# Normalising the left rows of a routed mixture in batches of four, then two, then one

## The edit

The left blocks are taken in batches of four as long as seven blocks are left over, and these go as 2, 2, 1, 1, 1: batches (37,4), (41,4), (45,4), (49,4), (53,4), (57,2), (59,2), 61, 62, 63 by first block and size. From block 53 on two blocks may be normalised in one turn. The turns of roots and stores follow from that: blocks 37 to 52 are normalised in turns 56 to 71 (54 to 69 before), 53 to 60 in 72, 72, 73, 73, 74, 74, 76, 76 (70 to 77 before), and 61, 62, 63 in 77, 78, 79 (78, 79, 80 before).

```diff
--- before.py
+++ after.py
@@ -81,7 +81,9 @@
 FRONT = LAG
 DW, BATCH = 8, 4
 SIZES = [BATCH] * (FULL // BATCH) + [FULL % BATCH] * (FULL % BATCH > 0)
-SIZES += [2] * (REST // 2) + [1] * (REST % 2)
+LAST = [2, 2, 1, 1, 1]
+SIZES += [BATCH] * ((REST - sum(LAST)) // BATCH) + LAST
+assert sum(SIZES) == NT
 BATCHES = [(sum(SIZES[:m]), size) for m, size in enumerate(SIZES)]
 PLACE = [(m, k) for m, (_, size) in enumerate(BATCHES) for k in range(size)]
 QUICK = FULL
@@ -96,7 +98,7 @@
     turns = []
     for n, (m, _) in enumerate(PLACE):
         soonest = turn_of(sum(BATCHES[m]) - 1) + (2 if n >= QUICK else 3 if n >= FULL else 4)
-        each = 2 if n == QUICK else 1
+        each = 2 if n == QUICK or n >= NT - BATCH - sum(LAST) else 1
         latest = turns[-1] if n else soonest
         turns.append(max(soonest, latest + (turns.count(latest) >= each)))
     return turns
```

## The program it belongs to

```python
def _layernorm(x, axis=-1, eps=1e-05):
    m = jnp.mean(x, axis=axis, keepdims=True)
    v = jnp.var(x, axis=axis, keepdims=True)
    return (x - m) / jnp.sqrt(v + eps)
...
        shared_out = (sh @ sw2 + sb2) / N_SHARED
        h1 = jax.nn.gelu(jnp.einsum('td,edh->teh', flat, rw1) + rb1[None], approximate=False)
        expert_out = jnp.einsum('teh,ehd->ted', h1, rw2) + rb2[None]
        mixed = jnp.einsum('ted,te->td', expert_out, weights)
        return (shared_out + mixed).reshape(b, s, d)
    x = L0_attn_u
    x = _layernorm(x + _L0_attn_ref(x, ...), axis=-1)
    x = _layernorm(x + _L0_ffn_ref(x, ...), axis=-1)
    return x
```

## Where the time went without the edit

| | |
|---|---|
| median of 3 runs | 341.33 us (341.01 to 341.84) |
| the profiled execution | 341.73 us, its span 339.9 us |
| mean granted TensorE clock | 0.991 |
| busy in the span | PE 324.4, PEld 298.4, DVE 259.2, POOL 214.1, ACT 194.0 us |

### Profiler output for the unedited kernel

The page is one execution under the profiler, slowest core; times in us unless marked ns, Lnnn a source line. Parts: engine busy times, 40 slices in busy tenths (PEclk is TensorE's granted clock), DMA queues, the critical chain, the costliest instruction groups (busy, mean ns, idle before and its releaser), DMA issues.

```text
span 339.9 us, 9063 instructions
## 1 busy us (share of the span) xinstructions
PE 324.4 (95%) x2558; PEld 298.4 (88%) x2558; DVE 259.2 (76%) x993; ACT 194.0 (57%) x546; POOL 214.1 (63%) x242
## 2 busy tenths in 40 slices
PE   4999999999999999999999999999999999999990
PEld 3577888899888899899998999999999999999990
DVE  4898998998989899877668666566656645878782
ACT  2223564548565354758455577777785666666650
POOL 3112124666776767267776477787887777677776
PEclk9999999999999999999999999999999999999996
DMA  6939973322221111012289989999863114766311
GB/s 166 313 115 326 317 240 103 119 98 98 81 82 50 51 68 66 3 49 99 101 265 269 303 273 322 305 303 286 259 178 119 53 53 117 190 188 195 97 41 39
DMA packets 42146, 54.38 MB, mean 160 GB/s; under 512 B 5434, under 2 KB 29844, under 8 KB 42100
## 3 DMA queue, kind: packets, MB, share of 16 engines
q1 hardware_dynamic: 35316, 36.80, 37.1%
q0 software_dynamic: 6416, 16.88, 14.1%
q10 hardware_dynamic: 368, 0.13, 0.1%
HBM read 33.28 MB, written 20.50 MB: 158 GB/s over the span
## 4 chain that ended last, share of the span: by engine, by line
PE 86%; DVE 7%; POOL 2%; issue 2%; ACT 1%; DMA 1%; ACTq 0%; POOLq 0%
PE bank L773 21%; PE bank L749 20%; PE bank L609 9%; PE bank L592 8%; PE bank L610 4%; PE bank L513 3%; PE bank L556 3%; PE bank L514 3%; PE bank L529 3%; PE bank L528 3%; PE bank L541 2%; PE bank L504 1%; PE bank L731 1%; DVE scan L1088 1%; DVE st L1109 1%
## 5 line engine op out<-in xcount | busy, mean ns | idle before, releaser
L1017 ACT ACTIVATE hid<-bank,wb 128x128 f32<-128x128 f32 x256 | 73.3, 369 | 24.0 <-PE bank L749 20.4
L773 PE MATMUL bank<-w2all,hid 128*128 (+1 forms) x620 | 82.6, 276 | 0.2
L850 POOL DMA_INDIRECT slot_rows<-pay,sidx x64 | 66.5, 1039 | 20.3 <-issue 18.0
L773 PEld LDWEIGHTS bank<-w2all,hid 128*128 128x128 f32 x620 | 75.5, 192 | 1.5 <-issue 1.3
L872 POOL DMA_INDIRECT out_dram<-pay x64 | 64.3, 1004 | 18.0 <-issue 15.2
L749 PE MATMUL bank<-x1T,wb 128*128 128x128 f32 x512 | 67.8, 275 | 0.0
L749 PEld LDWEIGHTS bank<-x1T,wb 128*128 128x128 f32 x512 | 62.2, 192 | 0.2 <-issue 0.2
L841 POOL TENSOR_TENSOR rstd<-ve,half 128x4 f32<-128x4 f32 x16 | 17.5, 1095 | 59.1 <-DVE nm L1120 59.1
L609 PE MATMUL bank<-s,hsb 128*128 128x128 f32 x256 | 40.1, 279 | 0.0
L1476 DVE SCALAR_TENSOR_TENSOR pay<-bank,pay 128x128 f32<-128x128 f32 (+1 forms) x51 | 17.8, 348 | 24.2 <-PE bank L773 22.3
L609 PEld LDWEIGHTS bank<-s,hsb 128*128 128x128 f32 x256 | 34.9, 191 | 1.2 <-issue 0.3
(11 more groups left out here) (201 smaller groups left out, 618.1 us busy)
## 6 DMA issues: line engine op xcount, KB each, us to landing
wb<-pair_weights SPq DMA_DIRECT2D x64, 258.0 KB, 4.0
pay<-slot_rows SPq DMA_DIRECT2D x37, 136.0 KB, 3.6
xg<-in_L_attn_u_dram SPq DMA_DIRECT2D x16, 256.0 KB, 3.5
pair_weights<-wall SPq DMA_DIRECT2D x2, 903.0 KB, 8.1
pair_weights<-wall SPq DMA_DIRECT2D x2, 774.0 KB, 10.6
pair_weights<-wall SPq DMA_DIRECT2D x2, 645.0 KB, 8.9
pair_weights<-wall SPq DMA_DIRECT2D x2, 516.0 KB, 7.7
wall<-in_L_ffn_rw_dram SPq DMA_DIRECT2D x8, 128.0 KB
```

The lines of the kernel that those rows point to most:

```text
L773: last = mm(ps_y[v][:, k * P:(k + 1) * P], hid[v][:, k, b, :], w, start=b == 0, stop=b == HB - 1)
L850: pool.indirect_dma_start(rows_d, bass.IndirectOffsetOnAxis(ap=sidx[:, t:t + 1], axis=0), row(t).bitcast(I32), None).then_inc(scattered if ...
L1017: last = act.activation(hid[v][:, k, b, :], ps_h[v][k][:, b * P:(b + 1) * P], ACT.Gelu, bias=w[:, HID + b:HID + b + 1])
```

## A guess before measuring

PE bounds the stage up to its last matrix product, with GpSimd nearly as full; then GpSimd's queue ends at 340.5 us instead of 338.2, plus 0.3 for VectorE, written as +2.5 us: 343.8 us, range 342.2 to 345.2.

## On the chip

| | before | after |
|---|---|---|
| median | 341.17 us (6 runs) | 343.75 us (6 runs) |
| profiled execution, span | 341.73, 339.9 us | 343.7, 341.9 us |
| mean granted clock | 0.991 | 0.990 |

What follows compares the result with a forecast made beforehand.

Steps and rivals of the forecast that it cites:

- The saving that bought nothing: Middle of the left blocks: the change halves GpSimd's roots, 1.095 us per four-wide one, but slack there makes this worth nothing.
- The sum: GpSimd after the last four-wide root: twelve stores, eleven gaps and five roots take 18.4 us, ending at 340.5 us, not 338.2.
- the nine: Stores said to be left on GpSimd at the turn after the last batch of four before the change, against twelve after.
- The 0.3 us it added for VectorE waiting on roots: At the end, tight normalisations, two in a turn, may make VectorE wait for roots and add 0.3 us.
- The way to the other side: GpSimd keeps up, block 63's root no longer queues behind two stores, saving about 1.3 us: 340.0 us; chance of faster 0.06.

## Review

### Why the prediction was right, and where it was not

The prediction said that the change makes GpSimd late rather than busy: with batches of four the stores begin two turns later, and the stores then left over run back to back until after TensorE's last product. It gave 343.8 us, +2.5 us; measured were 343.75 us, +2.6 us against 341.17, ratio 1.0075 (1.0055 to 1.0095).

**The cause.** The change is slower because its stores come late and then queue on GpSimd, and this queue sets the end. The first batch of four makes GpSimd wait 4.69 us for the statistics of its fourth block (0.84 us before, for a batch of two). From there the schedule gives one normalisation, and so one store, in a turn of 1.79 us, and the stores never catch up, though GpSimd would have the time: it waits 1.01 us for statistics ahead of the last four-wide root too. At that point twelve stores are left, where there were ten before. Three measurements bear this out, each of the stretch from the start of the last products to the end of the last store, which was 9.23 us before and 11.69 after the change, 2.46 us longer. With just the first of the left batches made of four, and the rest of the kernel as before, it was 2.49 us longer than before. With four of the twelve stores behind the last four-wide root left out of the changed kernel it was 9.17 us. With two normalisations allowed in every turn of the left blocks, the changed kernel got 0.91 us of the 2.46 back.

The batches of four are enough to cause the loss, but they are not the only thing in the change that is. With them taken back to twos and only the new end kept (2, 2, 1, 1, 1 and two normalisations in a turn) the stretch was still 1.80 us longer than before. So taking back all the fours saves only 0.66 us, while a single four without the new end already costs 2.49, and the 2.46 us can't be divided between the two halves of the change. All the fours without the new end were not tried.

**The saving that bought nothing.** The prediction said that fewer, wider roots save GpSimd time only where it has slack. They do save it: 212.2 us of busy time instead of 214.1. Between 285 and 320 us GpSimd is idle for 14.1 us (35 less 20.90) instead of 9.5. Of these 4.6 us more, 2.3 are the saving on roots; the rest is stores put off.

**The sum.** It put the end of the last four-wide root near 322.1 us; it was at 321.57, with the turns of this execution 0.49 us earlier (the last products begin at 328.46 us, not 328.95). It gave 18.4 us from there to the end of the last store; that took 18.58. Its four-wide root was priced at 1.095 us by a root of the first layer norm; this one took 1.04. And its own terms, 340.5 less 338.2 and 0.3 more, come to 2.6 us and not to the 2.5 that it wrote. Counted from equal distance to the last products, 320.53 us after and 321.02 before, both times at a root's start:

| | before, 321.02 to 338.18 | after, 320.53 to 340.15 |
|---|---|---|
| stores | 10, 10.29 us | 12, 12.27 us |
| roots | 5, 3.44 us | 6, 4.19 us |
| between them | 3.43 us | 3.16 us |
| in all | 17.16 us | 19.62 us |

The first stretch begins with this row of the kernel before:

```profile
321.02 0.72 POOL L868 TENSOR_TENSOR rstdb<-veb,half 128x2 f32<-128x2 f32 x1 [0.30 <-DVE veb L1508]
```

Two stores more are 1.98 us, the roots 0.75, and the idle time between them is 0.27 us less, since GpSimd no longer waits for statistics.

**What was off in it.** The prediction set twelve stores left at the last four-wide root against nine in the kernel before. By the trace it is twelve against ten: the store that began at 321.94 us was still to come at that point. The sum didn't use the nine, so the time was not touched. The 0.3 us it added for VectorE waiting on roots are not to be found on the path: VectorE does wait 5.5 us for roots from 316 us on (2.1 before), and the last products take 2.25 us instead of 2.03, but GpSimd has stores to do all the while.

**What it didn't see.** It took the new end for a small cost: it counted the added root and 0.3 us for two normalisations in a turn. Without the batches of four that end alone made the stretch 1.80 us longer, ratio 1.0072 (1.0043 to 1.0102). Of this the two normalisations in a turn cost 1.02 us when tried alone (ratio 1.0024, 1.0008 to 1.0040), and the three single blocks 0.00 us when tried alone (0.9994, 0.9977 to 1.0011); the other 0.8 us came only with both together, and the row that goes with them is a wait of 1.32 us: the root of the first single block stands ahead of the stores of the two blocks before it, and waits for its statistics. The costs don't add up: 2.49 us for one batch of four and 1.80 for the new end, against 2.46 for the whole change. A reading that fits the rows, though no run tries it by itself: where older stores are queued, as behind the batches of four, no store waits for the root just ahead of it (from 299 us on 0.19 to 0.20 us behind each root in the changed kernel, but 0.67 behind three roots with the new end alone). If it holds, the prediction's time came out because the batches of four build the queue that hides the cost of the new end. The prediction didn't work that out, and in this its number had luck.

**The way to the other side.** The prediction's strongest rival was that GpSimd keeps up and the last root is no longer behind two stores, 340.0 us. In the changed kernel the input of the last root is there at 335.51 us (335.36 and 0.15) and the root starts at 337.09: 1.58 us of queueing, the same as the 1.6 us before.

**What the last rows leave out.** The last store's row ends about 1.7 us before the span does (340.15 and 341.9 us), and so it did before the change (338.18 and 339.9). The Trainium skill, Perfetto Trace Analysis, section "DMA Instruction — SWDGE (GPSIMD)", says that a DMA issued by GpSimd ends in the profile when its descriptors are written and not when the data has moved. The traces agree as far as they go: 1.7 to 1.8 us follow the last store's row in each of the eight kernels, so this cancels in every comparison here. What happens in that time they don't show.

### What to carry to other kernels

An engine with slack on average is not free to start late: if the schedule hands it one unit in each step of the stage, a delay at the beginning is carried to the end. Here one batch of four at the beginning put every later store two turns (3.58 us) later in the schedule, and with nothing else changed the end came 2.49 us later. So ask of a wider batch not what it saves in each instruction but when its first result comes out, and whether the schedule lets the follower do two units in a turn afterwards.

Keep one older piece of work between a step and the step that depends on it by way of another engine. With one normalisation in a turn, GpSimd always had the store of an older block to issue while VectorE used the root just made. When two normalisations in a turn were allowed near the end, and nothing else was changed, that older store was gone: each store behind a root waited 0.67 us instead of 0.20, GpSimd's loop over two blocks took 3.72 us where TensorE's took 3.58, and the end came 1.02 us later, although work had been moved earlier.

Two parts of a change can each be enough for most of a loss. Here one batch of four without the new end cost 2.49 us and the new end without any cost 1.80, and only the second run shows how little it helps to take the fours back.

Where the times of single executions scatter by more than the effect, compare a stretch that begins at the same instruction in each trace.

### What the runs showed of the hardware

An indirect store of 128 rows holds GpSimd for 0.95 to 1.10 us, and the next one starts 0.30 us after it even with its data long there; a root behind a store starts 0.01 to 0.08 us after it, mostly 0.02, and a store behind a root after 0.18 to 0.20 us if its data are there. So a root of 0.58 us put between two stores makes a queue only 0.49 us longer (0.02, 0.58 and 0.19 in place of 0.30). A root (a power of -0.5 over 128 partitions) of four columns takes 1.03 to 1.04 us, of two 0.71 to 0.73, of one 0.55 to 0.58. The way from a root on GpSimd over the normalisation on VectorE back to the store takes 0.67 us, of which the normalisation is 0.35.
